# The first attention of a two-layer model as one program that steps by pairs of tiles

## The edit

The three programs become one, `first_attention`, without a barrier between. The pipeline steps by pairs of tiles, with lags 1 to 8 in pairs. Keys are made in two halves of eight batches, the second half, the values and the statistics of tiles 4 to 63 inside the first steps. ScalarE copies out the projection of a pair (`y`, 128x512) and GpSimd adds it to the residual rows at the next step; the output bias is no matmul any more but an addition of GpSimd to the residual rows. Cut, with simple statements drawn together into one line:

```diff
+def first_attention(nc, g, io, kbd, spare, wq, wo):
+    HT, QP, SC, PT, OT, OUT = 1, 2, 4, 5, 6, 7        # in steps of two tiles
+    PAIR = 2
+    N, COLS = NT // PAIR, PAIR * P
+    LOADS = (0, 1, 4, 8, 12, 16)
+    SPREAD_AT = (SC + 3, SC + 5)
+    HALF = B // 2
+    STATS = (slice(0, TPB), slice(TPB, 4 * TPB), slice(4 * TPB, NT))
+    BN_AT = {2: 9, 3: 9, 4: 10, 5: 10, 6: 10}
...
+            def _(sp):
+                sp.dma_start(ctx_t[:, :, key_cols(0)], ...); w_raw[:, 0] (Wk); key, query, value bias
+                load_x(0); w_raw[:, 2] (Wq); ctx_t[:, :, key_cols(1)]; w_raw[:, 1] (Wv)
+                load_mask(0); load_mask(1); bias <- bo on 128 rows; w_raw[:, 3] (Wo)
+                load_x(1); load_mask(2); load_mask(3); then load_x(2..15)
...
+            def _(pool):
...
+                # the tables and memsets that constants() and attention_prep() held
+                for h in range(KC):
+                    spread(0, h)
+                pool.wait_ge(loaded["bias"], 16)
+                for n in range(N + OUT + 1):
+                    if n in SPREAD_AT:
+                        spread(1, SPREAD_AT.index(n))
+                    if live(n, OUT + 1):
+                        u = n - OUT - 1
+                        rows = g.res[:, PAIR * u:PAIR * (u + 1), :]
+                        pool.wait_ge(s["y"], u + 1)
+                        pool.wait_ge(s["biased"], u + 1)
+                        nc.gpsimd.tensor_tensor(rows, rows, y[:, u % 2], ALU.add).then_inc(s["residual"], 1)
+                    if live(n, SC):
+                        u = n - SC
+                        for t in range(PAIR):
+                            pool.wait_ge(s["fill"], PAIR * u + t + 1)
+                            nc.gpsimd.tensor_tensor(v, v, fill[:, t], ALU.add).then_inc(s["filled"], 1)
+                        for t in range(PAIR):
+                            pool.wait_ge(s["max"], PAIR * u + t + 1)
+                            nc.gpsimd.tensor_tensor(v, v, bc(row_max[:, u % 2, t], 2, KEYS), ALU.subtract).then_inc(s["shifted"], 1)
+                        pool.wait_ge(s["normed"], u + 1)
+                        nc.gpsimd.tensor_tensor(rows, rows, bc(bias[:, :], 1, PAIR), ALU.add).then_inc(s["biased"], 1)
...
+            def _(pe):
+                keys(0, 0)
+                keys(0, 1)
+                for n in range(N + OUT):
+                    if n == 1:
+                        keys(1, 0); keys(1, 1)
+                    if 2 <= n < SC:
+                        for b in range(HALF * (n - 2), HALF * (n - 1)):
+                            values(b)                  # bias row now in two parts, 16 matmuls a batch
+                    if live(n, SC):  score(n - SC, 0)
+                    if live(n, OUT): project(n - OUT)  # into ps_y 128x512, no bias matmul
+                    if live(n, PT):  turn(n - PT, 0)
+                    if live(n, OT):  transpose the outputs of both tiles
+                    if live(n, SC):  score(n - SC, 1)
+                    if live(n, PT):  turn(n - PT, 1); weigh(n - PT, 0)
+                    if live(n, HT):  transpose the normed rows of both tiles
+                    if live(n, QP):  queries of both tiles, 12 matmuls of 256 columns
+                    if live(n, PT):  weigh(n - PT, 1)
...
+            def _(act):
+                for n in range(N + OUT):
+                    if n == 1: contexts(1); split(1); spread(0, 0); spread(0, 1)
+                    if n == 2: keys(1); split(3)
+                    if n in SPREAD_AT: spread(1, SPREAD_AT.index(n))
+                    copy_out(n - PT, 0); normed of pair n; o_parts high; copy_out(n - PT, 1)
+                    y of pair n - OUT (128x512); h_parts high; q_parts high; exponent 0; exponent 1
...
+            def _(dve):
+                for tile in range(TPB): last = measure(tile)
+                finish(0, last); split(2, 2); keys(0)
+                for n in range(N + OUT + 1):
+                    if n == 1: contexts(1); split(1, 3); measure tiles 4..15; finish(1, last)
+                    if n == 2: keys(1); split(3, 4)
+                    if 2 <= n < SC: values(b) of eight batches (one 128-row product each; was two 64-row ones on ACT)
+                    if n in BN_AT: measure BN_AT[n] tiles; after the last, finish(2, last)
+                    mask_and_fill(n - SC, 0); mask_and_fill(n - SC, 1); largest(n - SC, 0)
+                    normalise(n - PT, 0); o_parts low (128x512); largest(n - SC, 1)
+                    h_parts low (128x512); q_parts low (2 x 128x256); normalise(n - PT, 1)
+                    bn_stats of both tiles of pair n - OUT - 1
...
+def finish_tiles(nc, chain, g, tiles, done):       # was there for the tail; now the first rows' statistics too,
+                                                   # 17 short VectorE operations, no Sqrt on ScalarE
...
-        constants(nc, g)
-        kbd = wide[:, 0:2 * B * KC * HPG * KEYS].rearrange("p (a b m h k) -> p a b m h k", a=2, b=B, m=KC, h=HPG)
-        with nc.sbuf_tensor("values", [P, B, PAIRS, 2 * VC], F32) as vbd:
-            attention_prep(nc, g, io, 0, kbd, vbd, wq, wo)
-            attention(nc, g, io, 0, g.res, kbd.rearrange("p a b m h k -> p a b m (h k)"), vbd, wq, wo)
+        spare = Region(wide[:, :])
+        first_attention(nc, g, io, spare.take(F16, 2, B, KC, HPG, KEYS), spare, wq, wo)
```

More of the change, by code:

```diff
@@ L188, in finish_stats @@
     nc.vector.scalar_tensor_tensor(g.shift[:, 0:nt], g.mean[:, 0:nt], -1.0, g.rstd[:, 0:nt], ALU.mult, ALU.mult).then_inc(done, 1)
[L191 to L216, removed]
-        ps = g.psum
[L218 to L229, removed]
@@ new lines, with __init__, take @@
+class Region:
+    def __init__(self, words):
+        self.words, self.at = words, 0
+    def take(self, dt, *shape):
+        size = math.prod(shape) * (2 if dt in (F32, I32) else 1)
+        part = self.words[:, self.at:self.at + size]
+        self.at += size
+        assert self.at <= self.words.shape[1]
+        names = "abcdef"[:len(shape)]
+        part = part if dt == F16 else part.bitcast(dt)
+        return part.rearrange(f"p ({' '.join(names)}) -> p {' '.join(names)}", **dict(zip(names, shape)))
@@ L239, in _ @@
[L239 to L253, removed]
@@ L254, in _, with load_x @@
-                sp.wait_ge(bias_placed, 16)
+                ctx = io["ctx_T"].rearrange("(k p) n -> p k n", p=P)
+                weights = [io[f"L0_xattn_{name}"].rearrange("(k p) n -> p k n", p=P) for name in ("Wk", "Wv", "Wq", "Wo")]
+                by_pair = io["mask0"].rearrange("(u t p) k -> u p t k", t=PAIR, p=P)
+                def load_x(b):
+                    sp.dma_start(g.res[:, TPB * b:TPB * (b + 1), :], io["x"][b].rearrange("(t p) d -> p t d", p=P)).then_inc(x_loaded[sum(b >= first for first in LOADS) - 1], 16)
@@ L256, in _ @@
+                load_mask(3)
+                for b in range(2, B):
+                    load_x(b)
+                for u in range(MASKS, N):
+                    sp.wait_ge(s["masked"], PAIR * (u - MASKS + 1))
+                    load_mask(u)
+                    if u - MASKS in (OUT + 2, OUT + 4):
+                        spill((u - MASKS - OUT) // 2 - 1)
+                sp.wait_ge(s["stored"], 16 * OWN)
             @block.gpsimd
             def _(pool):
-                nc.gpsimd.memset(g.ones_rows[:, :], 1.0)
@@ L311, in _ @@
             @block.tensor
             def _(pe):
-                if layer:
-                    return
-                pe.wait_ge(split_lo, 1 + NW)
-                for h in range(KC):
-                    for c in range(2):
-                        for k in range(KC):
-                            for i, (a, b) in enumerate(PASSES):
-                                last = nc.tensor.matmul(ps[:, 2 * h + c], wkv[:, 0, a, k, P * h:P * (h + 1)],
-                                                        ctx_parts[:, b, k, 512 * c:512 * (c + 1)],
-                                                        start=(k == 0 and i == 0), stop=(k == KC - 1 and i == 2))
-                        last.then_inc(k_product, 1)
@@ new lines, in keys, with values, heads @@
+                def keys(c, h):
+                    for k in range(KC):
+                        for i, (a, b) in enumerate(PASSES):
+                            last = nc.tensor.matmul(ps[:, k_bank[c][h], :], wkv[:, 0, a, k, P * h:P * (h + 1)],
+                                                    ctx_parts[:, b, k, key_cols(c)],
+                                                    start=(k == 0 and i == 0), stop=(k == KC - 1 and i == 2))
+                    last.then_inc(s["k_product"], 1)
+                def values(b):
+                    out = [ps[KEYS * e:KEYS * (e + 1), v_bank[b % 4], 0:PAIRS * HD] for e in range(2)]
+                    def heads(row, e):
+                        return row.rearrange("c (p e d) -> c e p d", e=2, d=HD)[:, e]
+                    if b == 2:
+                        pe.wait_ge(s["k_lo"], 4 * KC)
```

(217 more changed lines are left out.)

645 lines of the change are left out of this document (256 added, 389 removed).

## What the kernel has to compute

```python
h = layernorm(x)
q = split_heads(h @ Wq + bq);  k = split_heads(ctx @ Wk + bk);  v = split_heads(ctx @ Wv + bv)
score = einsum('bhqd,bhkd->bhqk', q, k) / sqrt(16) * mask
score = where(score == 0, -1e9, score)
x = x + einsum('bhqk,bhkd->bhqd', softmax(score), v).merge_heads() @ Wo + bo
```

## Where the time went without the edit

| what | value |
|---|---|
| median of 3 runs | 1003.92 us (995.53 to 1005.66) |
| the profiled execution, its time and its span | 1005.39 us, 1003.6 us |
| spans of the eight cores | 986.4 to 1003.6 us |
| busy: TensorE, VectorE, ScalarE, GpSimd | 796.5, 812.1, 591.5, 460.5 us |
| granted clock, core 0, by stretch: 50 to 75, 100 to 400, 425 to 475 us | 0.50, 1.00, 0.57 then 0.50 |

### One profiled run, no edit

How to read it: one execution, slowest core, us unless ns; L and a number is a source line. 1 busy time by engine, 2 the same in 40 slices (tenths; PEclk the granted TensorE clock), 3 DMA queues, 4 the chain that set the end, 5 groups by cost and what they waited for, 6 DMA issues and landing times. The chain is left out here.

```text
span 1003.6 us, 17418 instructions; the slowest of 8 cores (986.4 to 1003.6 us)
## 1 busy us (share of the span) xinstructions
PE 796.5 (79%) x6264; PEld 573.6 (57%) x6264; DVE 812.1 (81%) x1512; ACT 591.5 (59%) x1016; POOL 460.5 (46%) x314
## 2 busy tenths in 40 slices
PE   2878999999999999992465666655847696799995
PEld 0556888888888888871222232233426384455663
DVE  4949999999999999825999999992759765878885
ACT  2636777777777777521687888873835362334341
POOL 2608888888888888815899400001005102000000
PEclk9658999999999999855699999986988597999998
DMA  6800000100000000004222100000004100011101
GB/s 191 229 6 9 7 8 28 29 8 8 7 9 7 9 7 9 1 1 156 75 79 79 42 1 0 1 1 21 1 8 125 45 2 0 17 48 48 48 17 42
DMA packets 36927, 35.81 MB, mean 36 GB/s; under 512 B 12771, under 2 KB 33510, under 8 KB 36838
## 3 DMA queue, kind: packets, MB, share of 16 engines
q1 hardware_dynamic: 36646, 34.12, 11.4%
q0 software_dynamic: 192, 0.52, 0.2%
HBM read 24.15 MB, written 10.49 MB: 35 GB/s over the span
## 5 line engine op out<-in xcount | busy, mean ns | idle before, releaser
L467 POOL TENSOR_TENSOR attn_probs<-attn_probs,attn_fill 128x1024 f32<-128x1024 f32 x64 | 151.2, 2363 | 71.6 <-DVE attn_fill L653 71.6
L944 PE MATMUL psum<-w_gu,ffn_in_h 128*128 128x512 f16 x384 | 97.7, 394 | 63.1 <-ACT ffn_in_h L1028 46.0
L541 PE MATMUL psum<-values,attn_probs_t 128*128 128x34 f32 x1024 | 124.8, 279 | 0.6 <-DVE attn_heads_out L623 0.5
L541 PEld LDWEIGHTS psum<-values,attn_probs_t 128*128 128x128 f32 x1024 | 124.6, 199 | 1.2 <-issue 1.2
L471 POOL TENSOR_TENSOR attn_probs<-attn_probs,attn_row_max 128x1024 f32<-128x1024 f32 x64 | 122.0, 1906 | 0.9 <-DVE attn_row_max L665 0.9
L591 ACT ACTIVATE attn_probs<-attn_probs 128x1024 f32<-128x1024 f32 x64 | 67.7, 1058 | 74.9 <-POOL attn_probs L471 74.9
L1038 ACT ACTIVATE ffn_x<-psum 128x1536 f16<-128x1536 f32 x64 | 94.4, 1474 | 25.4 <-DVE ffn_in_fold L1168 21.7
L944 PEld LDWEIGHTS psum<-w_gu,ffn_in_h 128*128 128x128 f16 x384 | 33.8, 101 | 119.0 <-ACT ffn_in_h L1028 53.5
L1691 PE MATMUL psum<-res 128*128 128x512 f16 x408 | 96.3, 387 | 1.5 <-DVE wide L2012 1.5
L644 DVE TENSOR_TENSOR attn_probs<-psum,attn_mask 128x1024 f32<-128x1024 f32 x64 | 77.7, 1213 | 0.7 <-PE psum L521 0.6
L865 POOL TENSOR_SCALAR res<-res,rstd,shift 128x256 f32<-128x256 f32 x64 | 76.7, 1217 | 1.2 <-DVE shift L188 1.2
(11 more groups left out here) (309 smaller groups left out, 1751.5 us busy)
## 6 DMA issues: line engine op xcount, KB each, us to landing
res<-x SPq DMA_DIRECT2D x16, 512.0 KB, 10.2
h_spill<-res SPq DMA_DIRECT2D x32, 256.0 KB, 2.1
res<-expert_cols SPq DMA_DIRECT2D x17, 384.0 KB, 3.1
attn_mask<-mask SPq DMA_DIRECT2D x64, 32.0 KB, 1.8
prep_ctx_t<-ctx_T SPq DMA_DIRECT2D x1, 1024.0 KB, 6.4
x_spill<-res SPq DMA_DIRECT2D x2, 512.0 KB, 3.7
wide<-x_spill SPq DMA_DIRECT2D x2, 512.0 KB, 5.3
out<-wide SPq DMA_DIRECT2D x8, 128.0 KB, 1.8
```

The lines of the kernel that those rows point to most:

```text
L467: nc.gpsimd.tensor_tensor(probs[:, slot], probs[:, slot], fill[:, :, :], ALU.add).then_inc(s["filled"], 1)
L541: last = nc.tensor.matmul(ps_v[:, 2 * pair:2 * pair + 2, :].rearrange("p h c -> p (h c)"), probs_t[:, slot, a], vbd[:, batch, pair], start ...
L944: last = nc.tensor.matmul(g.psum[:, 3 * j + b, :], h16[:, n % 2, k, j, :], w_gu[:, 0, k, S * b:S * (b + 1)], start=(k == 0), stop=(k == KC ...
```

## Expected

The prediction took GpSimd to bound the paired loop at 11.2 us a pair, near the old rate, with the gain at the ends. Loop, first fill, threaded work and end gave 7 - 15 + 11 - 16 = -13 us: 991 us, range 972 to 1010.

## Timing with the edit

The kernel now needs 3.1% more time.

The changed kernel takes 1033.02 us (median of 5 runs; 1030.12 to 1033.62 without the one disturbed run), against 1004.76 us for the kernel before in the same runs: a ratio of 1.0314, 95% interval 1.0259 to 1.0369. It is slower by 3%, and outside the range of 972 to 1010 us. The profiled execution has a span of 1028.3 us. Runs in which one die was slowed down are left out of ratios and intervals.

The account below looks back on a forecast made before the run.

Parts of the forecast that it names:

- GpSimd's work in a pair: Steady loop: two fills, two subtractions, a joined residual addition (1.3 us) and a bias addition (1.1) sum to 10.9 us.
- The waits beside it: Steady loop: waits on VectorE's fill and maximum bring a pair from GpSimd's 10.9 us to 11.2.
- The loop: Over 32 pairs, 11.2 us a pair against 11.0 before costs about 7 us.
- The pace before: Loop of the kernel before: a tile takes 5.48 us, so 11.0 us for two.
- TensorE as the limit of the loop before: Steady loop of the kernel before: TensorE has no gap, busy 50.00 us of 50, with GpSimd at 44.03.
- A slower outcome: Waits inside a pair do not overlap: 12.4 us a pair, 38 us more, 1029 us; chance 0.18 for slower by over 1%.
- The first fill: Start of the program: first keys ready on half the context, so the fill comes near 60 us instead of 75.56, 15 saved.
- Work threaded into the loop: First steps: threaded work returns as gaps, 8 us of low-key spreading on GpSimd and some 3 us of statistics.
- The end, from the last fill on: After the last fill: four pair steps need about 26 us instead of nearly 42, 16 saved.

## Looking back

### Why the prediction was wrong

The main cause of the 3%: the change made GpSimd the limit of the loop, with a pair at 12.15 us where two tiles took 11.16. GpSimd's own operations are 10.84 us of that, 1.25 of them the new bias addition. The other 1.3 us are two stretches of 0.63 us in which it stands still while VectorE makes a fill. From the first fill to the last, the paired pace costs 34 us more than before, and work threaded into the first steps 21 us; the earlier start and the shorter end save 29.5. With the bias addition left out the pair took 11.19 us and the kernel 1005.1 us; with the fill moved to ScalarE the pair took 10.84 us and the kernel 996.7 us, instead of 1033.0.

Point by point:

- **GpSimd's work in a pair, forecast as 10.9 us: right.** Two fill additions, two subtractions, the joined residual addition (forecast 1.3, measured 1.27) and the bias addition (forecast 1.1, measured 1.28) run in 10.84 us when nothing stops them.
- **The waits beside it, forecast as 0.3 us a pair: this step failed.** They are 1.3 us. The prediction took the 0.66 us that GpSimd idled in each tile of the kernel before for time to spare, since TensorE was busy without a gap. It was not to spare: most of it was VectorE's fill, during which GpSimd stands still. With an addition of 0.73 us put onto GpSimd in the kernel before, the tile went from 5.58 to 6.01 us and the kernel to 1027.6 us. The loop was forecast to cost 7 us; it costs 379.6 - 345.5 = 34.1 us.
- **The pace before, read as 11.0 us for two tiles, is an average.** In the steady loop two tiles took 11.16 us; the first ones, before the residual additions begin, took 4.85 us each. Those already showed the limit: GpSimd had no idle time but 0.63 us before each fill addition, with the fill drawn out to 1.71 us and TensorE busy for only 3.9 of the 5 us from 83 to 88 us:

```profile
83.63 2.37 POOL L467 TENSOR_TENSOR attn_probs<-attn_probs,attn_fill 128x1024 f32<-128x1024 f32 x1 [0.63 <-DVE attn_fill L653]
...
88.48 2.37 POOL L467 TENSOR_TENSOR attn_probs<-attn_probs,attn_fill 128x1024 f32<-128x1024 f32 x1 [0.63 <-DVE attn_fill L653]
```

```profile
86.69 1.71 DVE L653 TENSOR_SCALAR attn_fill<-attn_probs 128x1024 f32<-128x1024 f32 x1
```

- **TensorE as the limit of the loop before: right by a hair.** Without the bias matmul of 0.21 us the tile fell by only 0.04 us, for GpSimd and the fill together took 5.54 us. An engine at 100% in the records hid a second limit 0.7% behind it.
- **A slower outcome was named, 1029 us at 12.4 us a pair, with a chance of 0.18, but by another mechanism:** waits between scores, maximum and subtraction. These overlap: with the fill on ScalarE the same order of work runs at 10.84 us a pair with GpSimd never idle. That 1029 lies near the measured 1033 is luck.
- **The first fill, forecast 15 us earlier, near 60 us:** it came 10.3 us earlier, at 65.26. VectorE is busy for 51.3 us of that stretch, and two of its operations that take 0.69 us alone took 4.08 and 4.54 us beside work of GpSimd. How much of this delayed the first fill was not tried.
- **Work threaded into the loop, forecast as 11 us of gaps:** 20.9 us. The two spreads of low keys cost the 8 us forecast; the statistics were put at 3 us, but a pair waits for ten tiles of them and for the chain that finishes 48 tiles, 7.5 us at one place.
- **The end, from the last fill on, forecast 16 us shorter than 42:** 19.2 us, 22.5 against 41.7. Part of this is the core that was read: the two slowest cores of the kernel before needed 41.7 us, at a granted clock of 0.67 on average and then 0.50 (1.2 GHz, the lower of its two levels), the other six 29.8 to 34.0. Between the medians of the cores this part is 11.5 us shorter.

Together -10.3 + 34.1 + 20.9 - 19.2 = +25.5 us to the end of the program, where -13 was forecast. Of the 38.5 us between the two, 27 come from the pace of the loop, 10 from the threaded work and 5 from the first fill, less 3 from the end. Behind the program it is -0.9, which makes the 24.7 us between the two profiled spans but for rounding. The medians differ by 28 us.

How the fill stops GpSimd was shown apart from any wait for its result. With the fill on ScalarE and VectorE's old operation kept on a scratch tile, the pair took 11.71 us and the kernel 1021.7 us; with a reduction of the same 0.69 us in its place, 10.82 us and 998.3 us. The Trainium skill, "SBUF — State Buffer", section "Who interferes with whom", says that a VectorE `tensor_scalar` can take both of VectorE's port pairs, one of them shared with GpSimd, and whoever issues first keeps the other out for the whole operation, while `tensor_reduce` on this chip never does. The traces agree that both directions occur: VectorE's fill stretched from 0.69 to 1.82 us behind a running addition, and GpSimd lost time to each scratch operation, though 0.44 us and not the whole 0.69. The 0.63 us of the changed kernel is then this exclusion and the wait for the fill's result together; how the 0.19 us between them come about was not taken apart further.

Not tried: the threaded statistics in another place, and the bias put back into the projection's matmuls in the paired program.

### What to carry to other kernels

Before work is moved onto an engine with idle time, ask what ends that idle time and whether the engine could have run in it: here 0.66 us of idle time a tile held only about a quarter of a microsecond. For GpSimd, add to its own operations the VectorE operations that shut it out, and take that sum as its bound beside the busiest engine's. A small addition costs most of its length once the engine that gets it is at the limit or right behind it: the bias addition of 1.25 us made the pair 0.96 us longer, an addition of 0.70 us made the tile of the kernel before 0.43 us longer. The removal of such an exclusion (here the fill on ScalarE, which had the time) was worth 36 us.

### What the runs showed of the hardware

- VectorE's 128x1024 float32 `tensor_scalar` from SBUF to SBUF takes 0.69 us alone. Issued while a GpSimd addition runs, it shows 1.82 us in a pair of the steady loop and ends some 0.6 us after that addition; behind a spread of 4.07 us, before the steady loop, one shows 4.46 us.
- Where nobody waited for it, it cost GpSimd 0.44 us each time, less than its own 0.69; a reduction over 128x512, also 0.69 us, cost nothing (10.82 us a pair against 10.84).
- A VectorE subtraction with both inputs in SBUF, 128x512, took 4.08 us instead of 0.69 beside GpSimd's spread of 4.05 us:

```profile
18.46 4.05 POOL L318 TENSOR_TENSOR wide<-first_k_parts,head_mask 128x2048 f16<-128x2048 f16 x1 [12.86 <-DVE first_k_parts L612]
```

```profile
17.58 0.69 DVE L612 TENSOR_TENSOR first_k_parts<-wide,first_k_parts 128x512 f16<-128x512 f32 x1
...
18.97 4.08 DVE L612 TENSOR_TENSOR first_k_parts<-wide,first_k_parts 128x512 f16<-128x512 f32 x1
```

The two lines of VectorE are the same operation on two key groups; the second was issued 0.5 us after GpSimd had begun. VectorE lost over 3 us here. A `scalar_tensor_tensor` of VectorE, 128x512, likewise took 4.54 us instead of 0.69 beside the second spread, which took 4.97 us.
